# Storing each pixel twice instead of four times in the gather table of a deformable convolution

### Which function is being tuned?

```python
h = leaky_relu(batchnorm(conv2d(x, stem_w, stem_b, 4)))
offset = conv2d(h, off_w, off_b, 4)
py = base_y + kh + off[:, :, 0]
px = base_x + kw + off[:, :, 1]
y0 = jnp.floor(py)
x0 = jnp.floor(px)
...
v00 = corner(y0, x0)          # h[:, y0, x0], 96 channels, 0 outside the image
v01 = corner(y0, x0 + 1)
v10 = corner(y0 + 1, x0)
v11 = corner(y0 + 1, x0 + 1)
sampled = v00*(1-wy)*(1-wx) + v01*(1-wy)*wx + v10*wy*(1-wx) + v11*wy*wx
out = einsum('bckhw,ock->bohw', sampled, w)
```

### What does the change do?

A cell now holds a pixel and the one below it (768 bytes) and no longer the four pixels of a square (1536 bytes). The gather still fetches 1536 bytes from the start of the cell that it is given, so it reads that cell and the next one. Each store therefore writes each pixel once, in pieces of 384 bytes at a pitch of 768, where it wrote pairs of pixels in pieces of 768 bytes at a pitch of 1536. The order of the four corners in the ring goes from row by row to column by column, and the zeroed edges of the table are two DMAs instead of four.

```diff
--- before.py
+++ after.py
@@ -45,6 +45,7 @@
 BATCHES = COLS // BATCH
 SLOTS = 6
 CELL = 4 * C1
+PIXEL = 2 * C1
 PAD = GRID
 HEADS, DH, M = 12, 16, 64
 PAIRS = HEADS // 2
@@ -89,7 +90,7 @@
 
     a = dict(a)
     w = {n.split("_", 2)[2] if n.startswith("L0_") else n: ap for n, ap in a.items()}
-    table = nc.dram_tensor("cells", (PAD + GROUP * GRID * GRID, CELL), F32, kind="Internal").ap()
+    table = nc.dram_tensor("cells", (PAD + GROUP * GRID * GRID, PIXEL), F32, kind="Internal").ap()
     out_rows = out.rearrange("b t c -> (b t) c")
 
     with ExitStack() as ctx:
@@ -299,9 +300,8 @@
                     sp.wait_ge(ht_odd, 6 * g + 3 * (s + 1))
                     for slot in range(2):
                         first = PAD + s * SUB * GRID * GRID - slot * GRID
-                        dst = table[first:first + ROWS * GRID, slot * 2 * C1:(slot + 1) * 2 * C1]
-                        src = bass.AP(ring, s * HALF, [[SLOTS * BATCH * CELL, ROWS], [C1, GRID - 1], [1, 2 * C1]])
-                        sp.dma_start(dst.rearrange("(p x) c -> p x c", p=ROWS)[:, 0:GRID - 1, :], src).then_inc(h_stored[s], 16)
+                        dst = table[first:first + ROWS * GRID, slot * C1:(slot + 1) * C1]
+                        sp.dma_start(dst.rearrange("(p x) c -> p x c", p=ROWS), ht[:, s, :, :]).then_inc(h_stored[s], 16)
 
             def store_out(g):
                 sp.wait_ge(y_added, 9 * (g + 1))
@@ -330,11 +330,8 @@
             sp.wait_ge(zeroed, 3)
             zeros = kv[:, :, :, :, :].rearrange("p t q i c -> p (t q i c)")
             last = GROUP * GRID * GRID
-            sp.dma_start(table[0:PAD - 1, 0:2 * C1], zeros[0:PAD - 1, 0:2 * C1]).then_inc(edges, 16)
-            sp.dma_start(table[last:last + GRID - 1, 2 * C1:], zeros[0:GRID - 1, 0:2 * C1]).then_inc(edges, 16)
-            sp.dma_start(table[PAD - 1:PAD, :], zeros[0:1, 0:CELL]).then_inc(edges, 16)
-            sp.dma_start(table[PAD:, :].rearrange("(p a x) c -> p a x c", a=2, x=GRID)[:, :, GRID - 1, :],
-                         zeros[0:GROUP * GRID // 2, 0:2 * CELL].rearrange("p (a c) -> p a c", a=2)).then_inc(edges, 16)
+            sp.dma_start(table[0:PAD, 0:C1], zeros[0:PAD, 0:C1]).then_inc(edges, 16)
+            sp.dma_start(table[last:last + PAD, C1:], zeros[0:PAD, 0:C1]).then_inc(edges, 16)
             store_cells(0)
 
             for i in range(SLOTS):
@@ -402,7 +399,7 @@
 
             rearrange_rows(0)
             rearrange_rows(1)
-            pool.wait_ge(edges, 64)
+            pool.wait_ge(edges, 32)
             pool.wait_ge(nat_mm, 1)
             gather(0)
 
@@ -1060,7 +1057,7 @@
                             part_sum = running(k)[:, j, :]
                             ins = dve.scalar_tensor_tensor(acc[:, k % 3, j, :] if c == 3 else part_sum,
                                                            ring[:, k % SLOTS, j, C1 * c:C1 * (c + 1)],
-                                                           corner[:, BATCH * k + j, c // 2, c % 2:c % 2 + 1], part_sum,
+                                                           corner[:, BATCH * k + j, c % 2, c // 2:c // 2 + 1], part_sum,
                                                            ALU.mult, ALU.add)
                             if c < 3:
                                 chain.add(ins)
```

### What does the profiler show before the change?

How to read it: one execution, slowest core, us unless ns; L and a number is a source line. 1 busy time by engine, 2 the same in 40 slices (tenths; PEclk the granted TensorE clock), 3 DMA queues, 4 the chain that set the end, 5 groups by cost and what they waited for, 6 DMA issues and landing times.

```text
span 645.7 us, 7805 instructions
## 1 busy us (share of the span) xinstructions
PE 491.2 (76%) x2631; PEld 363.3 (56%) x2631; DVE 313.6 (49%) x1190; ACT 223.1 (35%) x536; POOL 148.9 (23%) x161
## 2 busy tenths in 40 slices
PE   3876320597982959989879679999859497898997
PEld 2442210365761737656757457567647274676786
DVE  2260421915647773266357572554667552547031
ACT  1513421602351542153424361535426330253231
POOL 1103574000235650000362710003345300000000
PEclk9987655587995879999878979999969699699599
DMA  3678454474863440018653510068434300000000
GB/s 78 145 213 255 137 157 129 110 187 126 239 191 114 127 121 1 0 54 256 188 146 84 157 50 1 1 171 239 151 95 137 85 2 1 0 1 2 14 1 14
DMA packets 58329, 67.43 MB, mean 104 GB/s; under 512 B 8158, under 2 KB 50470, under 8 KB 58290
## 3 DMA queue, kind: packets, MB, share of 16 engines
q1 hardware_dynamic: 47826, 38.54, 22.0%
q0 software_dynamic: 9216, 28.32, 14.8%
q10 hardware_dynamic: 1247, 0.07, 0.1%
HBM read 38.57 MB, written 28.35 MB: 104 GB/s over the span
## 4 chain that ended last, share of the span: by engine, by line
PE 52%; DVE 16%; another core or an unknown queue 9%; ACT 9%; issue 7%; DMA 4%; SPq 1%; POOL 1%; ACTq 0%; DVEq 0%; POOLq 0%
PE bank L527 10%; PE bank L668 9%; PE bank L679 9%; DMA cells<-ring 3%; PE bank L438 3%; ACT bank L813 3%; PE bank L453 3%; PE bank L616 3%; PE bank L597 2%; DVE bank L1061 2%; PE bank L559 2%; PE bank L601 2%; ACT h L794 2%; PE bank L460 2%
## 5 line engine op out<-in xcount | busy, mean ns | idle before, releaser
L399 POOL DMA_INDIRECT ring<-cells,cell x144 | 137.6, 956 | 323.1 <-DMA cells<-ring 251.8
L679 PE MATMUL bank<-w_down,hid 128*108 128x192 f32 (+1 forms) x432 | 84.8, 348 | 26.5 <-issue 21.9
L668 PE MATMUL bank<-xfT,w_up 96*128 96x288 f32 x288 | 93.9, 473 | 11.8 <-issue 7.1
L679 PEld LDWEIGHTS bank<-w_down,hid 128*108 128x108 f32 (+1 forms) x432 | 70.8, 174 | 36.7 <-issue 25.7
L1061 DVE SCALAR_TENSOR_TENSOR bank<-ring,corner,bank 128x96 f32<-128x96 f32 x240 | 58.2, 315 | 48.5 <-ACT bank L813 24.8
L668 PEld LDWEIGHTS bank<-xfT,w_up 96*128 96x128 f32 x288 | 60.6, 222 | 31.9 <-issue 10.2
L527 PE MATMUL bank<-shared,w_dcn 96*96 96x288 f32 x256 | 65.8, 419 | 0.6 <-issue 0.6
L504 PE MATMUL bank<-ident_sb,acc 128*96 128x128 f32 x144 | 28.6, 315 | 40.4 <-issue 25.1
L923 ACT ACTIVATE hid<-bank,b_up 128x288 f32<-128x288 f32 x72 | 34.5, 496 | 64.1 <-PE bank L668 47.8
L527 PEld LDWEIGHTS bank<-shared,w_dcn 96*96 96x96 f32 x256 | 42.9, 169 | 21.8 <-issue 3.2
L438 PE MATMUL bank<-xt,w_stem 96*96 96x384 f32 x96 | 42.8, 584 | 14.3 <-ACT h L794 14.3
(11 more groups left out here) (147 smaller groups left out, 626.9 us busy)
## 6 DMA issues: line engine op xcount, KB each, us to landing
cells<-ring SPq DMA_DIRECT2D x16, 1656.0 KB, 14.5
xs<-in_x_dram SPq DMA_DIRECT2D x32, 108.0 KB
ring<-cells,cell POOLq DMA_INDIRECT x144
w_up<-in_L_ffn_W_dram SPq DMA_DIRECT2D x2, 864.0 KB
w_down<-in_L_ffn_W_dram SPq DMA_DIRECT2D x3, 576.0 KB
hid<-in_L_tok_dcn_w_dram SPq DMA_DIRECT2D x1, 1152.0 KB, 10.6
out_dram<-y SPq DMA_DIRECT2D x8, 81.0 KB
w_qk<-in_L_attn_W_qkv_dram SPq DMA_DIRECT2D x24, 24.0 KB
```

Of the source, the lines that this page charges most:

```text
L399: pool.indirect_dma_start(ring[:, k % SLOTS, j, :], None, table[0:HALF_CELLS, :] if k < EARLY else table, bass.IndirectOffsetOnAxis(ap=cel ...
L668: mm = pe.matmul(ps[5 + n % 2][:, 0:TOK], w_up[:, kt, e, 128 * f:128 * f + 128], xfT[:, kt, :], start=(kt == 0), stop=(kt == 1))
L679: mm = pe.matmul(down_out(e, t), hid[:, e % 2, f, t0:t0 + n], w_down[:, e, f, :], start=(f == 0), stop=(f == FCH - 1))
```

### How long did it take before?

| | us |
|---|---|
| median of 3 runs | 644.22 |
| the profiled execution's own time | 647.53 |
| its span | 645.7 |
| PE busy in the span | 491.2 (76%) |
| DVE busy | 313.6 (49%) |
| ACT busy | 223.1 (35%) |
| POOL busy | 148.9 (23%) |
| DMA cells<-ring on the chain that ended last | 3% of the span |

### What was expected?

Stores and then gathers were taken to bound the first image group, while stores don't reach the path's end in later groups. One gain of about 7 us: 644.2 - 7 = 637 us, between 627 and 647.

### Faster or slower?

The edit cost 2.6% of the run time.

The changed kernel takes 661.92 us (median of 10 runs, 652.86 to 671.61) against 645.58 us before (10 runs, 636.54 to 649.8): ratio 1.0258, 95% interval 1.018 to 1.0336. The ratios in this document are taken from the fast runs of both kernels alone, so they are not quite the quotients of the medians. It is slower, whether by more than 2% the interval leaves open, and it is so though the stores did what they were meant to do. The profiled execution took 661.1 us, its span is 659.3 us.

What follows compares the result with a forecast made beforehand.

Steps and rivals of the forecast that it cites:

- Stores and then gathers bound the first image group: In the first image group the path runs through the stores, then gathers issued every 1.25 us; it shortens by about 7 us.
- The price of a small piece: Stores' 384-byte pieces, taken at about 38 ns each: four stores take 22 us instead of 26.
- the lower price: First group's stores at 26 ns a packet: POOL runs without a stop from about 48 us, gaining about 14 us.
- the prediction's strongest way to a slower kernel: 384-byte writes cost 95 ns: first group loses about 26 us, later ones about 10 each; near 700 us; over 2% slower 0.1.
- In the later groups almost nothing: In groups two to four stores don't reach the path's end, 16 us of slack in the fourth; almost no gain.

### Why was the prediction wrong?

The prediction was 637 us, between 627 and 647; the kernel took 661.92 us.

**Stores and then gathers bound the first image group: right.** It was said that this group's path goes through the stores and then through thirty gathers at 1.25 us each. After the change GpSimd issues its first gather at 48.8 us instead of 55.4, no longer stops at the seventh, and the group's convolution starts 16.3 us sooner (110.8 against 127.1 us).

**The price of a small piece: too high.** The gain in the first group was put at 7 us. For that, 38 ns were taken for a piece of 384 bytes, between an estimate of 26 ns, from a line through two sizes, and 47.5 ns, no saving at all. The sum had a slip too: 38 ns make the stores 22 us in place of 26, which is 4 us and not the 6 to 8 that the gain was built on. In the stores' busiest 7.3 us (41.5 to 48.8 us) the 16 DMA engines had 232 GB/s at a share of 0.94, that is 16 x 0.94 x 384 / 232 = 25 ns a piece, some loads mixed in. In the same stretch before it was 265 GB/s at 0.92, 43 ns for 768 bytes. So with the small pieces the bandwidth was about a seventh lower, and the gain was 16 us, near the 14 that the prediction named for the lower price, and not 7. The Trainium skill ("DMA: Bandwidth & Descriptors", Specifications) gives 512 bytes as the least transfer for full rate. The trace agrees that pieces of 384 bytes move less than those of 768, 247 against 288 GB/s when both are divided by their shares. The loss is far from the doubled cost, 95 ns a piece, by which the prediction's strongest way to a slower kernel went.

**"In the later groups almost nothing": the step that failed.** It was argued that in image groups two to four the last store comes 16 us before the blend needs data, so that sooner stores are worth nothing there. That held for the stores' own path, and left out that the stores paced GpSimd. Waiting for them had cut the first eighteen gathers of each of these groups into six and twelve, with a pause of 8 to 9 us. With faster stores the pause is gone, and the whole run moves up under the attention of the group before, a chain of short steps that hand over from engine to engine. The three stretches from one group's convolution to the next grew by 16.6, 5.6 and 14.1 us, more than twice the gain.

**The main cause, shown.** While a long run of gathers is issued, the other engines' hand-overs, where one waits for another's semaphore, come late: a copy on VectorE that started 0.85 us after its matmul in the kernel before started 9.4 us after it in the changed one, 3 us after the last gather's issue. With one wait added on GpSimd, so that in the later groups twelve of the eighteen gathers start behind the attention as they did before the change, and all the rest of the change kept, the kernel took 618.98 us, ratio 0.9584 to the kernel before. So the whole slowdown, and 43 us in all, hangs on when these gathers are issued. With all eighteen held back to that point, in one run, it took 641.12 us: a long run costs behind the attention too. With only a quarter of the bytes in these gathers it stayed at 663.89 us: it isn't the bytes. With nine gathers under the attention and nine behind it, it took 627.91 us, with twelve and six 633.88 us. After the late hand-overs the clock fell as well: in the stretch that lost 16.6 us TensorE was busy 9.6 us longer with the same matmuls, at a mean granted clock of 0.68 against 0.83.

**The stated way to a slower kernel** was a doubled price for small writes, 700 us. The kernel came out slower, but not by this way.

What stays open: whether the semaphore's update comes late or the waiting engine sees it late; whether the number of indirect DMAs or of their rows counts. Also open is why the last 117 us before the change, which it doesn't touch, took 111 us in the changed kernel and 111 to 112 us in each of its five variants: the norm and expert products of the tail ran at a granted clock of 0.87 in the profile before and 0.99 after. Up to 6 us of what these kernels gain on the one before may come from there; the 43 us between 661.92 and 618.98 hold none of it.

### What carries over to other kernels?

A wait that looks like pure loss can be what spaces out an engine's work. Before taking it away, list what the waiting engine will do sooner, for how long without a break, and which chain of short hand-overs runs at that time. If a faster producer makes GpSimd's gathers run earlier, hold them with a wait on an event behind the latency-bound stage, as long as their data is still early enough: here that one wait turned a ratio of 1.026 into 0.958. And where a trace has DMA pieces of two sizes, put the price that a line through them gives into the sum, and not a cautious middle: here the line gave 26 ns and the trace after the change about 25.

### What did the runs show of the hardware?

Indirect DMAs issued from GpSimd one every 1.25 us (0.95 us each) leave the other engines alone for some 7 to 11 us, six to nine of them. After that, dependent steps on VectorE that take 0.19 us from one to the next take 0.70 or 1.40 us, and a hand-over from TensorE to ScalarE and VectorE that takes 0.85 us from the matmul's start took 9.4 us; 2 to 3 us after the last issue all is as before. The TensorE hand-over is as late, 9.4 us, with 384 bytes for each partition as with 1536 (167.19 to 176.57 us in the kernel that fetched a quarter), and VectorE waiting on itself is slowed too. The Trainium skill ("SBUF — State Buffer", Who interferes with whom) says that "only the shared port pair causes contention", the pair that VectorE and GpSimd share, and "PE and ACT never wait on anyone". Here ScalarE stood 3 to 5 us before copies and activations whose data TensorE had made, so that lock doesn't explain the lateness. It lies before the operations, in the hand-over, and not in them: their own durations didn't change (0.16 us for the small ones in both phases).

In the stores' busiest 7.3 us, pieces of 384 bytes at a pitch of 768 in HBM reached 232 GB/s at a share of 0.94, some loads mixed in. Reads of 1536 bytes from addresses on a 768-byte grid kept the gathers' queue busy for about 5% longer than reads on a 1536-byte grid (15.2% of 659.3 us against 14.8% of 645.7); with twelve gathers held back it was the same (16.1% of 618.9 us).
